# Soft-plus and layer norm of a state-space block: VectorE operations given to ScalarE, and the order tables rewritten

## The edit

ScalarE, not VectorE, applies the layer norm: VectorE makes the shift, -mean * rstd, and ScalarE computes rstd * x + shift. In soft-plus, where exp(-|v|) was cut at 1/16 from above and below by VectorE, ScalarE now makes both parts with relu ahead of exp; the first two steps of the series become one square by ScalarE with a bias, so that VectorE does four operations where it did eight. The sums by TensorE are named by states, not by pairs, and the order tables of TensorE, ScalarE, VectorE and GpSimd are written anew.

```diff
-SMALL = 1 / 16
+LEAST = 2.7725887298583984
 SERIES = (1.0, -0.49999176, 0.33253264, -0.22751441)
+HALF_ROOT = SERIES[2] / SERIES[3] / 2
+REST = SERIES[1] / SERIES[3] - HALF_ROOT * HALF_ROOT
...
 TENSOR_ORDER = (
-    ("last sums", 7), ("project", 0), ("sums", 0), ("turn", 0), ("conv", 0), ("conv", 1), ("gate", 0), ("rank", 0),
-    ("sums", 1), ("dt", 0), ("direct", 0), ("sums", 2), ("sums", 3), ("sums", 4), ("sums", 5), ("sums", 6))
+    ("last sums", 14), ("last sums", 15), ("project", 0), ("sums", 0), ("sums", 1), ("direct", 0), ("turn", 0),
+    ("conv", 0), ("conv", 1), ("sums", 2), ("gate", 0), ("sums", 3), ("rank", 0), ("dt", 0), ("sums", 4), ("sums", 5),
+    ("sums", 6), ("sums", 7), ("sums", 8), ("sums", 9), ("sums", 10), ("sums", 11), ("sums", 12), ("sums", 13))
 SCALAR_ORDER = (
-    ("keep", 0), ("decay", 0), ("decay", 1), ("decay", 2), ("root", 0), ("decay", 3), ("decay", 4), ("decay", 5),
-    ("turn", 0), ("decay", 6), ("decay", 7), ("decay", 8), ("decay", 9), ("x", 0), ("z", 0), ("tables", 0),
-    ("decay", 10), ("decay", 11), ("rank", 0), ("decay", 12), ("decay", 13), ("mag", 0), ("decay", 14), ("log", 0),
-    ("decay", 15))
+    ("keep", 0), ("decay", 0), ("decay", 1), ("decay", 2), ("decay", 3), ("decay", 4), ("root", 0), ("decay", 5),
+    ("norm", 0), ("turn", 0), ("decay", 6), ("decay", 7), ("decay", 8), ("decay", 9), ("decay", 10), ("x", 0),
+    ("z", 0), ("tables", 0), ("decay", 11), ("rank", 0), ("decay", 12), ("decay", 13), ("mag", 0), ("decay", 14),
+    ("over", 0), ("relu", 0), ("decay", 15), ("small", 0), ("square", 0), ("under", 0), ("big", 0), ("log", 0))
 VECTOR_ORDER = (
-    ("input", 0), ("scan", 0), ("join", 0), ("scan", 1), ("input", 1), ("add", 0), ("stats", 0), ("scan", 2),
-    ("root", 0), ("norm", 0), ("scan", 3), ("scan", 4), ("scan", 5), ("scan", 6), ("input", 4), ("scan", 7),
-    ("scan", 8), ("scan", 9), ("scan", 10), ("scan", 11), ("scan", 12), ("scan", 13), ("soft", 0), ("scan", 14),
-    ("soft", 1), ("soft", 2), ("soft", 3), ("scan", 15), ("soft", 4), ("soft", 5), ("soft", 6), ("soft", 7), ("u", 0))
+    ("input", 0), ("scan", 0), ("scan", 1), ("join", 0), ("input", 1), ("add", 0), ("stats", 0), ("scan", 2),
+    ("root", 0), ("norm", 0), ("scan", 3), ("scan", 4), ("scan", 5), ("scan", 6), ("scan", 7), ("input", 4),
+    ("scan", 8), ("scan", 9), ("scan", 10), ("scan", 11), ("scan", 12), ("scan", 13), ("scan", 14), ("scan", 15),
+    ("soft", 0), ("soft", 1), ("soft", 2), ("soft", 3), ("u", 0))
 POOL_ORDER = (
-    ("input", 2), ("input", 3), ("read", 0), ("read", 1), ("input", 5), ("input", 6), ("read", 2), ("read", 3),
+    ("input", 2), ("read", 0), ("input", 3), ("read", 1), ("input", 5), ("input", 6), ("read", 2), ("read", 3),
     ("input", 7), ("read", 4), ("read", 5), ("read", 6), ("read", 7))
...
+        if what == "norm":
+
+            a.wait_ge(f["shift"], k + 1)
+            if k >= 1:
+                a.wait_ge(f["turned"], k)
+            for t in range(CT):
+                last = a.activation(m.xn[:, t, :], self.residual(k)[:, t, :], ACT.Identity, scale=self.rstd[:, t:t + 1],
+                                    bias=self.shift[:, t:t + 1])
+            last.then_inc(f["normed"], 1)
...
+        if what == "relu":
+            a.wait_ge(f["dt_raw"], NCH * (k + 1))
             for c in range(NCH):
                 a.activation(m.relu[:, c], self.half(WIDE, c), ACT.Relu, bias=bias(c)).then_inc(f["dt_out"], 1)
+        if what == "over":
+
             a.wait_ge(f["abs"], NCH * (k + 1))
+            a.activation(m.over[:], m.mag[:], ACT.Relu, bias=m.w.neg_least[:]).then_inc(f["over"], 1)
+        if what == "small":
+            a.wait_ge(f["over"], k + 1)
             a.wait_ge(f["dt_out"], NCH * (k + 1))
-            a.activation(m.small, m.mag[:], ACT.Exp, scale=-1.0).then_inc(f["exp"], 1)
+            a.activation(m.small, m.over[:], ACT.Exp, scale=-1.0, bias=m.w.neg_least[:]).then_inc(f["small"], 1)
+        if what == "square":
+            a.wait_ge(f["small"], k + 1)
+            a.activation(m.series[:], m.small, ACT.Square, bias=m.w.half_root[:]).then_inc(f["squared"], 1)
+        if what == "under":
+
+            a.wait_ge(f["abs"], NCH * (k + 1))
+            if k >= 1:
+                a.wait_ge(f["dt"], k)
+            a.activation(m.big[:], m.mag[:], ACT.Relu, scale=-1.0, bias=m.w.least[:]).then_inc(f["under"], 1)
+        if what == "big":
+            a.wait_ge(f["under"], k + 1)
+            a.activation(m.big[:], m.big[:], ACT.Exp, bias=m.w.neg_least[:]).then_inc(f["big"], 1)
         if what == "log":
-            a.wait_ge(f["soft"], 7 * k + 1)
+            a.wait_ge(f["big"], k + 1)
             a.activation(m.big[:], m.big[:], ACT.Ln, bias=m.w.one[:]).then_inc(f["logged"], 1)
...
         if what == "norm":
+
             v.wait_ge(f["newton"], 3 * (k + 1))
             if k >= 1:
-                v.wait_ge(f["turned"], k)
-            for t in range(CT):
-                last = v.tensor_scalar(m.xn[:, t, :], self.residual(k)[:, t, :], self.moments[:, t, 0:1],
-                                       self.rstd[:, t:t + 1], ALU.subtract, ALU.mult)
-            last.then_inc(f["normed"], 1)
+                v.wait_ge(f["normed"], k)
+            v.scalar_tensor_tensor(self.shift[:], self.moments[:, :, 0], -1.0, self.rstd[:], ALU.mult, ALU.mult)\
+                .then_inc(f["shift"], 1)
...
         if i == 0:
-            v.wait_ge(f["exp"], k + 1)
-            v.tensor_scalar(big, e, SMALL, None, ALU.max).then_inc(step, 1)
+            v.wait_ge(f["squared"], k + 1)
+            v.scalar_tensor_tensor(p, p, REST, e, ALU.add, ALU.mult).then_inc(step, 1)
             return
         v.wait_ge(step, at + i)
         if i == 1:
-            v.tensor_scalar(e, e, SMALL, None, ALU.min).then_inc(step, 1)
-
+            v.scalar_tensor_tensor(e, p, SERIES[0] / SERIES[3], e, ALU.add, ALU.mult).then_inc(step, 1)
         if i == 2:
-            v.tensor_scalar(p, e, SERIES[2] / SERIES[3], None, ALU.add).then_inc(step, 1)
+            v.scalar_tensor_tensor(e, e, SERIES[3], m.relu[:], ALU.mult, ALU.add).then_inc(step, 1)
         if i == 3:
-            v.tensor_tensor(p, p, e, ALU.mult).then_inc(step, 1)
-        if i == 4:
-            v.scalar_tensor_tensor(p, p, SERIES[1] / SERIES[3], e, ALU.add, ALU.mult).then_inc(step, 1)
-        if i == 5:
-            v.scalar_tensor_tensor(e, p, SERIES[0] / SERIES[3], e, ALU.add, ALU.mult).then_inc(step, 1)
-        if i == 6:
-            v.wait_ge(f["dt_out"], NCH * (k + 1))
-            v.scalar_tensor_tensor(e, e, SERIES[3], m.relu[:], ALU.mult, ALU.add).then_inc(step, 1)
-        if i == 7:
             v.wait_ge(f["logged"], k + 1)
```

More of the change, by code:

```diff
@@ L1055, in __init__ @@
         self.one, self.log_small = sb("one", [P, 1]), sb("log_small", [P, 1])
+        self.least, self.neg_least, self.half_root = (sb(n, [P, 1]) for n in ("least", "neg_least", "half_root"))
         self.eps = sb("eps", [P, 1])
@@ L1181, in pool @@
         g.memset(self.one[:], 1.0).then_inc(self.set, 1)
-        g.memset(self.log_small[:], SMALL).then_inc(self.set, 1)
+        g.memset(self.log_small[:], 0.0).then_inc(self.set, 1)
+        g.memset(self.least[:], LEAST).then_inc(self.set, 1)
+        g.memset(self.neg_least[:], -LEAST).then_inc(self.set, 1)
+        g.memset(self.half_root[:], HALF_ROOT).then_inc(self.set, 1)
         g.wait_ge(self.here, 16 * self.LOADS)
@@ L1201, in scalar @@
     def scalar(self, a):
-        a.wait_ge(self.set, 2)
+        a.wait_ge(self.set, 5)
+        a.activation(self.log_small[:], self.log_small[:], ACT.Exp, bias=self.neg_least[:]).then_inc(self.set, 1)
+        a.wait_ge(self.set, 6)
         a.activation(self.log_small[:], self.log_small[:], ACT.Ln, bias=self.one[:]).then_inc(self.set, 1)
@@ L1247, in __init__ @@
         self.rank = sb("rank", [DR, CH])
-        self.mag, self.big, self.series = (sb(n, [P, NCH, CH]) for n in ("mag", "big", "series"))
+        self.mag, self.over, self.big, self.series = (sb(n, [P, NCH, CH]) for n in ("mag", "over", "big", "series"))
         self.state = sb("state", [P, PAIRS, RUN])
@@ L1305, in __init__ @@
         self.chip, self.m = chip, m
-        names = ("stats", "moments", "log", "var", "rough", "newton", "normed", "turned", "h", "conv", "gate", "x_silu",
-                 "z_silu", "ranked", "rank_out", "bc_out", "dt_raw", "dt_out", "abs", "exp", "soft", "logged", "dt", "u")
+        names = ("stats", "moments", "log", "var", "rough", "newton", "shift", "normed", "turned", "h", "conv", "gate", "x_silu",
+                 "z_silu", "ranked", "rank_out", "bc_out", "dt_raw", "dt_out", "abs", "over", "small", "squared", "under", "big", "logged", "soft", "dt", "u")
         self.f = {n: chip.sem("mf_" + n) for n in names}
@@ L1314, in __init__ @@
         self.stats, self.moments = sb("stats", [P, CT, 6]), sb("moments", [P, CT, 2])
-        self.var, self.tmp, self.log, self.rstd = (sb(n, [P, CT]) for n in ("var", "tmp", "log", "rstd"))
```

(35 more changed lines are left out.)

## What the kernel has to compute

```python
def _mamba_block(h, ...):                       # four layers, one after another, h = layer norm of the residual
    x, z = split(einsum('bld,ed->ble', h, in_w))
    x = silu(causal_conv(x, cw) + cb)           # 4 taps
    x_dbl = einsum('bld,ed->ble', x, xp_w)
    dt = softplus(einsum('blr,dr->bld', x_dbl[..., :DT_RANK], dtp_w) + dtp_b)
    Bc, Cc = x_dbl[..., DT_RANK:DT_RANK + D_STATE], x_dbl[..., DT_RANK + D_STATE:]
    A = -exp(A_log)                             # 16 states per channel
    # per position: hstate = exp(dt * A) * hstate + (dt * x) * B;  y = sum over states of hstate * C
    y = (ys + Dp * x) * silu(z)
    return einsum('ble,de->bld', y, out_w)
```

## Baseline

| | us |
|---|---|
| time, median of 3 runs (range) | 678.46 (678.04 to 680.02) |
| the profiled execution's own time | 678.33 |
| its span on the slowest core (core 6; all cores 669.8 to 676.5) | 676.5 |
| VectorE (DVE) busy | 501.4, 74% |
| TensorE (PE) busy | 394.8, 58% |
| GpSimd (POOL) busy | 301.4, 45% |
| ScalarE (ACT) busy | 275.3, 41% |
| last soft-plus operation (line 1698), 8 times: first start, last start | 231.7, 496.0 |
| GpSimd input and read products (lines 1464, 1499), mean of one | 2.349, 2.349 |

### One profiled run, no edit

The page is one execution under the profiler, slowest core; times in us unless marked ns, Lnnn a source line. Parts: engine busy times, 40 slices in busy tenths (PEclk is TensorE's granted clock), DMA queues, the critical chain, the costliest instruction groups (busy, mean ns, idle before and its releaser), DMA issues. The chain is left out here.

```text
span 676.5 us, 6740 instructions; the slowest of 8 cores (669.8 to 676.5 us)
## 1 busy us (share of the span) xinstructions
PE 394.8 (58%) x1485; PEld 237.0 (35%) x1486; DVE 501.4 (74%) x1326; ACT 275.3 (41%) x638; POOL 301.4 (45%) x169
## 2 busy tenths in 40 slices
PE   2289899496754158686868788685866420000322
PEld 1157678265423134352535353442532120000111
DVE  4368788378583597989798987989799369995655
ACT  1167766133223446473737555564835130000012
POOL 5302600160140088696977778786969410001000
PEclk9679899789695659697887969597888865555555
DMA  3495000000000334325070705234160000001000
GB/s 83 124 270 148 4 1 2 1 0 1 0 0 2 132 117 109 143 48 203 12 240 0 235 16 151 100 77 174 33 218 1 0 2 7 0 2 17 1 0 8
DMA packets 23898, 45.39 MB, mean 67 GB/s; under 512 B 7354, under 2 KB 13619, under 8 KB 23731
## 3 DMA queue, kind: packets, MB, share of 16 engines
q1 hardware_dynamic: 23219, 44.82, 21.9%
q10 hardware_dynamic: 640, 0.16, 0.2%
HBM read 42.49 MB, written 0.39 MB: 63 GB/s over the span
## 5 line engine op out<-in xcount | busy, mean ns | idle before, releaser
L1499 POOL TENSOR_TENSOR m_read<-m_state,m_c_rep 128x1024 f32<-128x1024 f32 x64 | 149.2, 2349 | 40.2 <-DVE m_state L1484 40.1
L1416 PE MATMUL bank<-m_read,ident 128*128 128x512 f32 x256 | 133.4, 666 | 47.4 <-POOL m_read L1499 47.4
L1464 POOL TENSOR_TENSOR m_inp<-m_u_kept,m_b_rep 128x1024 f32<-128x1024 f32 x40 | 93.3, 2349 | 44.6 <-DMA m_b_rep<-m_rows 32.1
L1445 ACT ACTIVATE bank<-bank,w_a 128x256 f32<-128x256 f32 x256 | 98.9, 449 | 11.6 <-DVE m_state L1484 11.1
L1484 DVE TENSOR_TENSOR_SCAN m_state<-bank,m_state,m_inp 128x256 f32<-128x256 f32 x128 | 85.1, 728 | 10.2 <-ACT bank L1445 9.2
L1484 DVE TENSOR_TENSOR_SCAN m_state<-bank,m_inp 128x256 f32<-128x256 f32 x128 | 77.6, 667 | 18.0 <-ACT bank L1445 17.2
L1416 PEld LDWEIGHTS bank<-m_read,ident 128*128 128x128 f32 x256 | 51.2, 208 | 111.7 <-POOL m_read L1499 62.8
L448 DVE TENSOR_REDUCE s_top<-bank 128x1 f32<-128x512 f32 x64 | 43.9, 685 | 14.5 <-PE bank L395 13.3
L529 ACT ACTIVATE s_prob<-bank,s_shift 128x512 f32<-128x512 f32 x64 | 43.9, 688 | 23.6 <-DVE s_shift L455 23.5
L1563 PE MATMUL bank<-m_h_t,w_taps 128*128 128x256 f32 x128 | 47.1, 546 | 5.2 <-ACT m_h_t L1598 5.2
L2077 PE MATMUL bank<-db_follow,db_below 77*77 77x512 f16 x2 | 1.3, 633 | 77.4 <-DVE db_follow L2020 75.4
(11 more groups left out here) (420 smaller groups left out, 746.0 us busy)
## 6 DMA issues: line engine op xcount, KB each, us to landing
m_b_rep<-m_rows SPq DMA_DIRECT2D x32, 512.0 KB, 10.4
m_c_rep<-m_rows SPq DMA_DIRECT2D x32, 512.0 KB, 10.6
w_taps<-in_mb_conv SPq DMA_DIRECT2D x1, 2048.0 KB
w_in_w<-in_mb_in SPq DMA_DIRECT2D x1, 1024.0 KB
s_k<-kparts SPq DMA_DIRECT2D x6, 128.0 KB
s_q<-qparts SPq DMA_DIRECT2D x6, 128.0 KB
w_out_w<-in_mb_out SPq DMA_DIRECT2D x1, 512.0 KB
w_xp_w<-in_mb_xp SPq DMA_DIRECT2D x1, 384.0 KB
```

Of the source, the lines that this page charges most:

```text
L1416: done = pe.matmul(self.chip.bank[:, SUM, :], self.chip.ident[:], m.read[:, q % READS, n].rearrange("p c t -> p (c t)"), start=(p == 0 and ...
L1445: last = a.activation(self.half(DECAY + at % DECAYS, c), m.step[:, c], ACT.Exp, scale=m.w.a[:, k // CHUNKS, c, n:n + 1])
L1464: return eng.tensor_tensor(lanes(m.inp[:, q % INPUTS]), u.unsqueeze(1).broadcast_to([P, PAIR, NCH, CH]), over_channels(m.b_rep, p), ALU.mult)
L1499: g.tensor_tensor(m.read[:, q % READS], lanes(m.state[:, p]), over_channels(m.c_rep, p), ALU.mult)\
```

## Forecast, written ahead of the run

VectorE was taken to bound the steady passes: of 3.2 us shed about half stays, 1.7 us per pass; seven passes give 12 us, the first front half 1 to 1.5 more; 678.5 - 13.5 = 665 us, range 654 to 675.

## Timing with the edit

The edit saved 1.7% of the run time.

The changed kernel takes 666.95 us (median of 4 runs, 666.45 to 668.21) against 679.0 us before: a ratio of 0.983, 95% interval 0.981 to 0.985. The profiled execution has a span of 664.6 us on its slowest core, now core 0.

The account below looks back on a forecast made before the run.

Parts of the forecast that it names:

- its two terms: On VectorE, per pass: four of eight soft-plus operations removed, 2.73 us, and the normising operations less one small one, about 0.4 us.
- The wait of the residual add for the projection: Join behind the second scan: one input product, 1.20 us, covers the 2.08 us projection, so VectorE idles about 0.9 us.
- One decay issued ahead of the silu activations: On ScalarE: one more decay ahead of the table loads wins back some of the scan's 3.6 us wait per pass.
- 1.4 us later was forecast: After the later join: statistics, turn, convolution and silu start about 1.4 us later in the pass.
- the sum: Per steady pass: 3.2 us of VectorE work removed, about half expected as gain; a pass at 36.1 us, 1.7 less.
- Its added passes: ScalarE behind the second scan table: about four passes more of 0.60 us each, two ahead of the series, two under it.
- The first front half: The first front half, a bare chain outside the seven passes: 1 to 1.5 us more gain.
- The way to the other side: B and C rows leave ScalarE about 3 us later; if GpSimd ends later, a pass takes 38.8 us: 685 us; slower 0.06.
- The rival that fell: Theory B of the experiments: new orders are the gain, through the faster convolution and the decay issued earlier; no chance given.

## Afterwards

### Why the prediction was right, and where a step of it missed

The forecast was 665 us, 13.5 us less; measured were 666.95, 12.05 less. The main cause is the one it named: VectorE bounds a pass of the state-space stage, and the four soft-plus operations of 0.68 us that left it came off the pass in full. With the new soft-plus alone the kernel took 659.6 us, 19.0 less than before, and a pass 2.86 us less, for 2.73 us of operations removed. With the norm put back on VectorE, a pass of the changed kernel grew by 0.49 us, for 0.44 us of work. The effects nearly add up: -2.86 for soft-plus, +1.42 for the orders alone and -0.49 for the norm make -1.93, and the changed kernel's pass is 1.86 us shorter (35.62 for 37.48, mean of eight cores).

**How much is given back.** The prediction took 3.2 us of VectorE work off a pass (its two terms make 3.1) and gave 1.5 of it back to new waits. Split by VectorE operation, with the idle time before each, the changed kernel loses 3.35 us per pass to the division of work and gets 1.49 back. The size was right, the places largely were not; that the total came out so near is in part luck. With the new orders alone the kernel took 687.7 us, 9 us more than before, and a pass 1.42 us more.

- The wait of the residual add for the projection was put at 0.9 us per pass. In the changed kernel it is 0.43 over all cores, with the orders alone 0.74.
- One decay issued ahead of the silu activations and their table loads was to win back some of the scan's wait behind them. The scan's waits fell only from 3.7 to 3.5 us per pass, and 0.3 to 0.7 us of them on core 0 are new, for the last decay. The silu did begin later in the pass, 20.4 us after u began instead of 19.2, where 1.4 us later was forecast, but not because the convolution was late: it ended after 18.0 us instead of 19.1. In one pass it ended at 357.6 us, and the silu began at 360.4, behind two decays, which waited for the scan, and a table load. The decay put ahead of the silu is part of that queue.
- The largest item, 0.86 us per pass, was in no term of the sum. The small operation that adds epsilon to the variance now begins earlier in a GpSimd product and ends with it: in six passes it takes 1.34 us on average over the cores, instead of 0.32. With this operation given to ScalarE the changed kernel took 657.7 us, 9.2 less, and a pass 1.21 us less. That is the step that failed: the sum priced each VectorE operation at its duration of before, though the reordering moves it against another engine's work.

On this the Trainium skill, page "SBUF — State Buffer", section "Who interferes with whom", says that GpSimd and VectorE share one pair of SBUF ports, that a VectorE tensor_scalar may use it, and likewise a tensor_tensor with both inputs in SBUF, and that whoever comes second blocks until the first instruction is over. The trace agrees: of the 64 variance operations of the changed kernel on its eight cores, 56 began while a GpSimd product ran, and each ended within 0.03 us of a product's end; the eight others took 0.17 us. The kernel before has the same stall, only shorter: there, too, 56 of 64 began inside a product, on average 0.40 us before its end, where it is 1.26 us in the changed kernel.

**ScalarE.** Its added passes were priced at 0.60 us, the exp of before, which has no bias tile (a bias read from memory for each partition); those of the change have one and take 0.69 to 0.77 us. The Trainium skill, page "ScalarE: Activation LUTs", section "What ACT_TABLE_LOAD costs", gives 0.093 us for each such operand. The rows of this case differ by more: in the kernel before, the exp without one took 0.602 us and the logarithm with one 0.722; the exp that took the first one's place, with a bias tile, takes 0.773. No run changed the bias tile alone. The last decay now stands behind the first of these passes and the relu, and the scan waits 0.3 to 0.7 us for it, where it did not wait before. The logarithm is ready 0.10 to 0.16 us before the last operation needs it.

**Outside the passes.** The first front half was to give 1 to 1.5 us; u begins for the first time at 231.1 us instead of 231.5 (mean of the cores), 0.4 less. From the last u to the end the program takes 1.8 us more (181.7 for 179.9). So 7 x 1.86 + 0.4 - 1.8 = 11.6 us, the change of the mean span of the eight cores, 673.8 to 662.1.

**The way to the other side.** The strongest way that the prediction saw to a slower kernel was that the rows B and C leave ScalarE later and GpSimd's first product waits for them. They leave it 10.2 us ahead of the end of u instead of 12.8, near the 3 us forecast. GpSimd's first product then begins about 1.1 us after u is copied on cores 0, 3, 4 and 6, up to 3.4 us in one pass, and 0.1 us after it on the other four, as in the kernel before. In the changed kernel that costs little: a pass takes 35.69 us on those four cores and 35.55 on the others, and a few products later GpSimd waits for a scan anyway, 3.5 us in one pass. With the new soft-plus alone, the three cores with the longest such delays (0.6 to 1.2 us) took 35.0 to 35.7 us for a pass, the others 34.0 to 34.5; whether the delay is the cause there, no run shows.

**The rival that fell.** The convolution became faster by a third, from 5.87 to 3.72 us in a pass, at a granted clock of 1.00 instead of 0.66 in that stretch. It looks like the gain and is not: with the orders alone it ran at that rate in every pass, and the kernel was slower by 9 us.

### What to carry to other kernels

Here work taken from the engine that bounds a stage came off in full, as that engine did not come to wait elsewhere for it; change the division of work and the order of work in separate steps, for here the first gave 19 us and the second took 9 away. After a reordering compare the mean duration of the same small operations, not only the waits: a stall inside an instruction shows as busy time. And check a named releaser against the timeline before believing in a new wait.

### What the runs showed of the hardware

In the changed kernel a VectorE operation on two numbers per partition, the variance plus epsilon, took 0.17 us where no GpSimd product was running when it began, and up to 2.14 us, to the product's end, where one was. Most VectorE operations that run beside the products, the soft-plus ones with an operand in PSUM among them, kept their durations (0.66 to 0.76 us for those of soft-plus). TensorE's convolution took 3.72 us in a pass at a granted clock of 1.00, and 5.87 us where the clock of the stretch was 0.66.
